# Eight-step attention blocks: the product with V in four places of two key tiles instead of seven

## The chip, the cores and the metric

The kernel runs on one core of a Trainium2 chip. The metric is the device time of one execution in microseconds (us). A core has TensorE (PE), VectorE (DVE), ScalarE (ACT) and GpSimd (POOL), each with a queue of its own that it works in order, and SyncE (SP), which here issues DMAs. Engines wait for one another by counting semaphores.

## The reference

Input is x, 8 graphs of 1024 nodes with 128 channels, and one adjacency of 1024 x 1024. Four layers follow each other, each as `x = layernorm(x + layer(x))`: an attention of a graph network, three products with the adjacency, two of them with batch norms, and as the last layer a masked attention with four heads of 32 channels. Only this last one concerns the change:

```python
qkv = (h @ W).reshape(Bn, Nn, 3, H, HEAD_DIM).transpose(2, 0, 3, 1, 4)
q, k, v = qkv[0], qkv[1], qkv[2]
mask = jnp.where(adj == 0, -jnp.inf, 0.0)
attn = jax.nn.softmax(jnp.einsum('bhid,bhjd->bhij', q, k) / np.sqrt(HEAD_DIM) + mask, axis=-1)
out = jnp.einsum('bhij,bhjd->bhid', attn, v)
```

## The kernel before

`layer3` works graph by graph. A graph has 32 steps: 8 row tiles of 128 nodes times 4 heads. Eight steps form a block, which has a pair of row tiles and all four heads; step st of a graph belongs to block st // 8, head st % 8 // 2 and row tile st % 2 of the pair. All four heads of a block are needed before its product with V can run, so that product runs eight steps later, spread over the steps of the next block. `walk` unrolls the steps of two graphs per turn of a hardware loop, the first and the last graph outside of it, and every engine has its own `step` function that issues its work for step st and for steps ahead and behind. The order on each engine is just the order of the calls in that function.

For step st the work goes like this:

- PE `scores` (L1455), issued three steps ahead: two products of 128 x 512 into one of two PSUM tiles pS.
- DVE `row_min` (L1576), issued two steps ahead: adds the mask, writes e_s and the row minimum, which frees pS.
- ACT `exponential` (L1524), issued one step ahead, with the sum of the row.
- PE `turn` (L1438): eight transposes, four into pE0 and four into pE1. Each of the two has one buffer and is waited for separately.
- `evacuate`: ACT copies pE0 into et (L1532); DVE copies pE1 (L1585), except in steps of `BOTH` (st % 4 == 1), where ACT copies it as well (L1536).
- PE `attend` (L1469), for the block before: one key tile takes four products, one for each head, of 128 x 256, that write 32 partitions each of one PSUM tile pV and accumulate over the eight key tiles. The trace counts each product twice, so a tile is x8 there. The first tile's call carries the waits, the last one's the signal.
- ACT `copy_sum` in step 7 of the block after (L1542), PE `turn_out` in the step after that (L1481), DVE `finish` one step later (L1591 to L1606), the layer norm's statistics on DVE in step 5 (L123, L127), and POOL's share and SP's store (L1361) behind those.

On PE the order inside a step is `turn`, `prepare`, `scores` three steps ahead, `turn_out`, `attend`.

In steps 10 to 13 and 20 to 23 `prepare` makes the next graph's operands through one PSUM tile p_prep: the transposed x in steps 10 and 11, K in 12 and 13, Q in 20 and 21, V in 22 and 23 (L1423, L1430, L1427). For K and Q, ACT writes the high part hi_s (L1520) and DVE the low part lo_s (L1568), and p_prep is free after the latter. SP then copies both parts into stacked operands by DMA, 16 for K in its step 14 (L1324, `stack_k`), behind the store of a finished block, and 16 for Q in each of steps 22 and 31 (L1328). ACT may write hi_s for Q only when the K copies have landed.

The dictionary `ATTEND` (L1283) says, by the offset of the step within the block, which key tiles `attend` issues there.

Of the kernel before, what the change touches and what calls it, by code (L numbers as in the profile page):

```python
# [241 lines left out]
def layer0(nc, x, adj, W, b_lin, b_out, keep):  # L242
# [13 lines left out]
    NP = len(PREP)  # L256
    ATTEND = (range(0, 3), range(3, NT))
    with ExitStack() as ctx:
# [60 lines left out]
        def _(pe):  # L319
# [43 lines left out]
            def attend(b, par, ib, tiles):  # L363

                if 0 in tiles:
                    done(pe, "et_done0", b * STEPS + 2 * ib + 2)
                    done(pe, "et_done1", b * STEPS + 2 * ib + 2)
                    if ib == 0:
                        done(pe, "x_left", b * NP + NP)
                    free(pe, "y_done", b * PAIRS + ib)  # L370
                for j in tiles:
                    last = nc.tensor.matmul(pV[:, 0, :], h_n[par][:, j, :], et[ib % 2][:, j, :], start=j == 0, stop=j == NT - 1)  # L372
                if NT - 1 in tiles:
                    last.then_inc(s["v_ps"], 1)
# [7 lines left out]
            def step(at, st):  # L382
# [8 lines left out]
                if behind := at(st - 2):  # L391
                    attend(behind[0], behind[1], behind[2] // 2, ATTEND[behind[2] % 2])

# [869 lines left out]
def layer3(nc, keep, out):  # L1263
# [16 lines left out]
    ORDER = list(PREP.values())  # L1280
    NP = len(ORDER)
    BOTH = range(1, STEPS, 4)
    ATTEND = {0: [0], 1: [1], 2: [2, 3], 3: [4], 4: [5], 5: [6], 6: [7]}  # L1283
    LOADS = 16 * 4 * NH
    with ExitStack() as ctx:
        m = Mem(nc, ctx, "l3")
# [120 lines left out]
        def _(pe):  # L1407
# [51 lines left out]
            def attend(b, par, ib, tiles):  # L1459

                if 0 in tiles:
                    done(pe, "et_done0", b * STEPS + 8 * ib + 8)
                    done(pe, "et_done1", b * STEPS + 8 * ib + 8)
                    if ib == 0:
                        done(pe, "x_left", b * NP + ORDER.index((V, 1)) + 1)
                    free(pe, "oT_done", b * PAIRS + ib)
                for j in tiles:
                    for h in range(NH):
                        last = nc.tensor.matmul(pV[h * HD:(h + 1) * HD, :], v_n[par][:, j, h * HD:(h + 1) * HD],  # L1469
                                                et[ib % 2][:, h, j, :], start=j == 0, stop=j == NT - 1)  # L1470
                if NT - 1 in tiles:
                    last.then_inc(s["v_ps"], 1)

            def turn_out(b, par, ib):
                done(pe, "oT_done", b * PAIRS + ib + 1)
                if not (isinstance(b, int) and b == 0 and ib == 0):
                    pe.wait_ge(s["turned_left"], b * PAIRS + ib)
                last_graph = isinstance(b, int) and b == NB - 1
                done(pe, "x_left", (b + 1) * NP + (0 if last_graph else sum(st < 8 * ib + 16 for st in PREP)))
                for i2 in range(2):  # L1480
                    last = nc.tensor.transpose(p_prep[:, i2 * P:(i2 + 1) * P], oT[:, ib % 2, i2 * P:(i2 + 1) * P], keep.ident[:])  # L1481
                last.then_inc(s["o_ps"], 1)

            def step(at, st):
# [6 lines left out]
                if (behind := at(st - 9)) and behind[2] % 8 == 7:  # L1491
                    turn_out(behind[0], behind[1], behind[2] // 8)
                if (behind := at(st - 8)) and behind[2] % 8 in ATTEND:
                    attend(behind[0], behind[1], behind[2] // 8, ATTEND[behind[2] % 8])

# [134 lines left out]
def graph_layers(nc, x, adj, L0_W, L0_b_lin, L0_b, L1_W1, L1_W2, L1_W3, L2_W1, L2_b1, L2_g1, L2_be1, L2_W2, L2_b2, L2_g2, L2_be2,  # L1630
                 L3_W, out):
    with ExitStack() as ctx:
        m = Mem(nc, ctx, "keep")
        keep = Keep()
        keep.x_all = m.sb("x_all", [P, NB * BC])
        keep.neg_a = m.sb("neg_a", [P, NT, N], BF16)
        keep.ident = m.sb("ident", [P, P])
        keep.ident_b = m.sb("ident_b", [P, P], BF16)
        keep.rows = m.sb("rows", [P, NT])
        keep.w_qkv = m.sb("w_qkv", L3_W.shape)  # L1640
        keep.has_edge = m.sb("has_edge", [P, NT])
        layer0(nc, x, adj, L0_W, L0_b_lin, L0_b, keep)
        with ExitStack() as graph:
            keep.a2t = Mem(nc, graph, "graph").sb("a2t", [P, NT, N], F32R)
            turn_adjacency(nc, keep)
            layer1(nc, L1_W1, L1_W2, L1_W3, keep)
            layer2(nc, L2_W1, L2_b1, L2_g1, L2_be1, L2_W2, L2_b2, L2_g2, L2_be2, L3_W, keep)
        layer3(nc, keep, out)
# [22 lines left out]
```

## Time and profile before

| | |
|---|---|
| median of three runs | 1573.17 us (1572.59 to 1579.14) |
| the profiled execution, span from first to last instruction | 1564.2 us |
| the profiled execution's own time | not listed beside its span |
| busy: PE, DVE, ACT, POOL | 1433.5, 1059.2, 928.9, 268.6 us |
| last layer in the trace, first transposes of a step to the end | 975.46 to 1564.2 us |

A busy time is the sum of the durations of an engine's instructions; for PE their ends are modelled and neighbours overlap, so the distance between starts tells more than a duration. Idle time of an engine matters only where another one waits for it.

### The profile page before, as it was taken

To read this page: it belongs to the slowest core of one execution; us is meant where nothing else is said; L and a number is where in the kernel's file an instruction comes from. 1 tells how busy PE (TensorE), PEld (TensorE's weight loads), DVE (VectorE), ACT (ScalarE), POOL (GpSimd) and SP (SyncE) were. 2 spreads that over 40 slices of the span, in tenths; PEclk is the share of its full clock that TensorE was granted. 3 is DMA by queue.
4 is the path that set the end of the run, shared out by engine and by line. 5 is a ranking of instruction groups with operands and counts; after the bars stand their busy time and mean duration, and the time that the engine had idled before them with its cause. 6 is when DMAs were issued, how large, how long until landed. Compare 5 with 4: busy or idle time off the path is not lost. (4 is left out here: it accounts for less than half of the span.)

```text
span 1564.2 us, 28123 instructions
## 1 busy us (share of the span) xinstructions
PE 1433.5 (92%) x9396; PEld 1096.3 (70%) x9396; DVE 1059.2 (68%) x2145; ACT 928.9 (59%) x1682; POOL 268.6 (17%) x406
## 2 busy tenths in 40 slices
PE   5999999979999999999499644999999999999997
PEld 4888888868888888888387432666666666666664
DVE  5988899833242333421677863888988898888896
ACT  3666666642141231411334865988888898888896
POOL 2244344310010000100540021011111111111112
PEclk9999999989999999999799765999999999999999
DMA  7000000000000000000000003322222323131310
GB/s 218 1 1 1 0 0 0 0 25 1 1 0 0 0 0 0 0 0 0 13 1 0 0 0 74 82 68 62 63 65 63 71 53 82 43 89 35 88 39 15
DMA packets 39940, 48.98 MB, mean 31 GB/s; under 512 B 8480, under 2 KB 26272, under 8 KB 39840
## 3 DMA queue, kind: packets, MB, share of 16 engines
q1 hardware_dynamic: 39456, 46.89, 12.3%
q8 instruction: 59, 0.97, 0.3%
q10 hardware_dynamic: 384, 0.79, 0.2%
q14 instruction: 41, 0.34, 0.1%
HBM read 9.90 MB, written 4.19 MB: 9 GB/s over the span
## 5 line engine op out<-in xcount | busy, mean ns | idle before, releaser
L1576 DVE CUSTOM_DVE_ANT_0 l_e_s<-l_pS,keep_neg_a 128x1024 f32<-128x1024 f32 x256 | 312.2, 1220 | 29.9 <-PE l_pS L1455 22.9
L1524 ACT ACTIVATE l_e_s<-l_e_s,l_rmin 128x1024 f32<-128x1024 f32 x256 | 296.2, 1157 | 18.6 <-DVE l_rmin L1576 17.9
L1438 PEld LDWEIGHTS l_pE<-keep_ident,l_e_s 128*128 128x128 f32 x2048 | 220.6, 141 | 108.4 <-issue 103.2
L1438 PE MATMUL l_pE<-keep_ident,l_e_s 128*128 128x128 f32 x2048 | 280.1, 280 | 7.1 <-issue 5.3
L679 PE MATMUL l_ps<-graph_a2t,l_n_hi 128*128 128x512 f32 x512 | 201.3, 393 | 4.4 <-DVE l_n_lo L802 4.4
L679 PE MATMUL l_ps<-graph_a2t,l_n_lo 128*128 128x512 f32 x512 | 200.5, 392 | 0.0
L1455 PE MATMUL l_pS<-l_k,l_q 128*128 128x512 f32 x512 | 192.7, 458 | 7.8 <-DMA l_q<-l_lo_s 7.8
L1532 ACT COPY l_et<-l_pE 128x512 f32<-128x512 f32 x256 | 149.8, 585 | 36.1 <-PE l_pE L1438 33.2
L1469 PE MATMUL l_pV<-l_et,l_v_n 128*32 128x256 f32 x2048 | 155.7, 389 | 0.0
L1585 DVE COPY l_et<-l_pE 128x512 f32<-128x512 f32 x192 | 132.3, 689 | 25.2 <-PE l_pE L1438 23.9
L140 POOL TENSOR_TENSOR l_ln_ve<-l_ln_mv,l_ln_consts 128x2 f32<-128x2 f32 x64 | 12.9, 202 | 691.1 <-DVE l_ln_mv L127 691.1
L423 ACT ACTIVATE l_e_s<-l_e_s,l_rmin 128x1024 f32<-128x1024 f32 x64 | 73.7, 1152 | 86.9 <-DVE l_rmin L523 86.7
L372 PE MATMUL l_pV<-l_et,l_h_n 128*128 128x256 f32 x512 | 120.9, 379 | 1.7 <-DVE l_y L537 1.7
L679 PEld LDWEIGHTS l_ps<-graph_a2t,l_n_hi 128*128 128x128 f32 x512 | 97.0, 189 | 24.4 <-issue 4.6
L809 DVE TENSOR_TENSOR l_f_lo<-l_ps,l_f_hi 128x512 fp32r<-128x512 f32 x48 | 32.6, 690 | 117.1 <-ACT l_f_hi L761 117.1
L679 PEld LDWEIGHTS l_ps<-graph_a2t,l_n_lo 128*128 128x128 f32 x512 | 97.0, 189 | 19.9
L372 PEld LDWEIGHTS l_pV<-l_et,l_h_n 128*128 128x128 f32 x512 | 96.7, 189 | 17.1 <-issue 2.1
L1469 PEld LDWEIGHTS l_pV<-l_et,l_v_n 128*32 128x32 f32 x2048 | 44.2, 108 | 79.7 <-issue 73.1
L1455 PEld LDWEIGHTS l_pS<-l_k,l_q 128*128 128x128 f32 x512 | 80.5, 193 | 22.3 <-issue 19.4
L761 ACT ACTIVATE l_f_hi<-l_ps 128x512 fp32r<-128x512 f32 x48 | 28.0, 595 | 107.7 <-PE l_ps L679 107.5
L511 DVE TENSOR_TENSOR l_t_s<-l_pS,keep_neg_a 128x1024 f32<-128x1024 f32 x64 | 78.0, 1219 | 18.0 <-PE l_pS L359 17.8
L523 DVE CUSTOM_DVE_ANT_0 l_e_s<-l_e_s,l_t_s 128x1024 f32<-128x1024 f32 x64 | 78.3, 1223 | 0.2 <-DVE l_e_s L518 0.2
(225 smaller groups left out, 2582.6 us busy)
## 6 DMA issues: line engine op xcount, KB each, us to landing
l_q<-l_hi_s SPq DMA_DIRECT2D x128, 64.0 KB, 2.0
l_q<-l_lo_s SPq DMA_DIRECT2D x124, 64.0 KB, 2.0
l_k<-l_hi_s SPq DMA_DIRECT2D x56, 128.0 KB, 2.4
l_k<-l_lo_s SPq DMA_DIRECT2D x56, 128.0 KB, 2.5
keep_x_all<-in_x SPq DMA_DIRECT2D x8, 512.0 KB, 7.1
l_a_f<-in_adj SPq DMA_DIRECT2D x8, 512.0 KB, 10.1
out_x<-l_y SPq DMA_DIRECT2D x32, 128.0 KB, 1.8
l_k<-l_k SPq DMA_DIRECT2D x12, 128.0 KB, 2.8
```

Of the source, the lines that this page charges most:

```text
L372: last = nc.tensor.matmul(pV[:, 0, :], h_n[par][:, j, :], et[ib % 2][:, j, :], start=j == 0, stop=j == NT - 1)
L423: nc.scalar.activation(e_s[:, st % 4, :], e_s[:, st % 4, :], ACT.Exp, bias=rmin[:, st:st + 1], scale=-1.0, accum_out=rsum[:, st:st + 1]).t ...
L511: nc.vector.tensor_tensor(t_s[:, st % 4, :], pS[st % 2][:].rearrange("p a b -> p (a b)"), keep.neg_a[:, st, :], ALU.mult).then_inc(s["t_do ...
L523: nc.vector.tensor_tensor_reduce(out=e_s[:, st % 4, :], in0=e_s[:, st % 4, :], in1=t_s[:, st % 4, :], scale=1.0, scalar=3e38, op0=ALU.add, ...
L679: last = nc.tensor.matmul(bank(job)[:], v[:, at:at + P], keep.a2t[:, t, n * BANK:(n + 1) * BANK], start=t == 0 and k == 0, stop=t == NT - ...
L1438: last = nc.tensor.transpose(pE[k][:, j * P:(j + 1) * P], e_s[:, st % 4, (4 * k + j) * P:(4 * k + j + 1) * P], keep.ident[:])
L1455: last = nc.tensor.matmul(pS[st % 2][:, k, :], q4[:, h, at:at + P], k4[par][:, h, k * BANK:(k + 1) * BANK], start=True, stop=True)
L1469: last = nc.tensor.matmul(pV[h * HD:(h + 1) * HD, :], v_n[par][:, j, h * HD:(h + 1) * HD], et[ib % 2][:, h, j, :], start=j == 0, stop=j == ...
L1524: nc.scalar.activation(e_s[:, st % 4, :], e_s[:, st % 4, :], ACT.Exp, bias=rmin[:, st:st + 1], scale=-1.0, accum_out=rsum[:, st // 8, st % ...
L1532: nc.scalar.copy(et[ib % 2][:, h, 0:4, i2 * P:(i2 + 1) * P], pE[0][:].rearrange("p (j i) -> p j i", i=P))\
L1576: nc.vector.tensor_tensor_reduce(out=e_s[:, st % 4, :], in0=pS[st % 2][:].rearrange("p a b -> p (a b)"), in1=keep.neg_a[:, 2 * ib + i2, :] ...
L1585: nc.vector.tensor_copy(et[ib % 2][:, h, 4:8, i2 * P:(i2 + 1) * P], pE[1][:].rearrange("p (j i) -> p j i", i=P))\
```

## The change

`ATTEND` has four entries of two key tiles each instead of seven entries. Nothing else is edited; the tiles, their order and their sum are the same.

```diff
-    ATTEND = {0: [0], 1: [1], 2: [2, 3], 3: [4], 4: [5], 5: [6], 6: [7]}
+    ATTEND = {0: [0, 1], 2: [2, 3], 4: [4, 5], 6: [6, 7]}
```

## Rows read from the trace of the kernel before

**Rows 1.** Page, section 1: busy time, share of the span and instructions of each engine.

```profile
PE 1433.5 (92%) x9396; PEld 1096.3 (70%) x9396; DVE 1059.2 (68%) x2145; ACT 928.9 (59%) x1682; POOL 268.6 (17%) x406
```

**Rows 2.** Stretches: window, busy us and count by engine, granted clock, DMA share, GB/s.

```profile
1200.00:1300.00 100.00, 100.00 (x856) 64.44 (x849) 88.02 (x178) 88.17 (x161) 14.53 (x26) 1.00 0.23 53
```

**Rows 3.** Timeline, PE, plain block: start us, us, engine, line, operation, out<-in, shapes, count.

```profile
1265.60 1.11 PE L1438 MATMUL l_pE<-keep_ident,l_e_s 128*128 128x128 f32 x8
...
1267.90 1.09 PE L1438 MATMUL l_pE<-keep_ident,l_e_s 128*128 128x128 f32 x8
...
1269.96 1.09 PE L1438 MATMUL l_pE<-keep_ident,l_e_s 128*128 128x128 f32 x8
...
1271.45 1.07 PE L1469 MATMUL l_pV<-l_et,l_v_n 128*32 128x256 f32 x16
1272.45 1.09 PE L1438 MATMUL l_pE<-keep_ident,l_e_s 128*128 128x128 f32 x8
...
1273.94 0.64 PE L1469 MATMUL l_pV<-l_et,l_v_n 128*32 128x256 f32 x8
1274.51 1.09 PE L1438 MATMUL l_pE<-keep_ident,l_e_s 128*128 128x128 f32 x8
...
1280.69 1.09 PE L1438 MATMUL l_pE<-keep_ident,l_e_s 128*128 128x128 f32 x8
...
1282.12 1.11 PE L1438 MATMUL l_pE<-keep_ident,l_e_s 128*128 128x128 f32 x8
```

**Rows 4.** Timeline, DVE, steps 7, 0 and 1; in brackets idle time and releaser.

```profile
1281.82 0.69 DVE L1585 COPY l_et<-l_pE 128x512 f32<-128x512 f32 x1 [0.18 <-PE l_pE L1438]
...
1283.62 0.69 DVE L1585 COPY l_et<-l_pE 128x512 f32<-128x512 f32 x1
1284.22 1.22 DVE L1576 CUSTOM_DVE_ANT_0 l_e_s<-l_pS,keep_neg_a 128x1024 f32<-128x1024 f32 x1
...
1285.36 0.20 DVE L1591 RECIPROCAL l_rinv<-l_rsum 128x8 f32<-128x8 f32 x1
...
1286.97 1.22 DVE L1576 CUSTOM_DVE_ANT_0 l_e_s<-l_pS,keep_neg_a 128x1024 f32<-128x1024 f32 x1
```

**Rows 5.** Timeline, ACT, copies in steps 7 and 1 and an exponential.

```profile
1281.38 0.59 ACT L1532 COPY l_et<-l_pE 128x512 f32<-128x512 f32 x1 [0.29 <-PE l_pE L1438]
...
1285.10 0.59 ACT L1532 COPY l_et<-l_pE 128x512 f32<-128x512 f32 x1
1285.58 0.59 ACT L1536 COPY l_et<-l_pE 128x512 f32<-128x512 f32 x1
1286.06 1.16 ACT L1524 ACTIVATE l_e_s<-l_e_s,l_rmin 128x1024 f32<-128x1024 f32 x1
```

**Rows 6.** Timeline, PE: step 12 of two graphs, steps 21 and 22 of the first.

```profile
1219.79 1.09 PE L1438 MATMUL l_pE<-keep_ident,l_e_s 128*128 128x128 f32 x8
...
1240.94 1.09 PE L1438 MATMUL l_pE<-keep_ident,l_e_s 128*128 128x128 f32 x8
1241.87 1.08 PE L1430 MATMUL l_p_prep<-l_xT,keep_w_qkv 128*128 128x512 f32 x2
...
1243.92 1.09 PE L1438 MATMUL l_pE<-keep_ident,l_e_s 128*128 128x128 f32 x8
...
1440.60 1.09 PE L1438 MATMUL l_pE<-keep_ident,l_e_s 128*128 128x128 f32 x8
```

**Rows 7.** Timeline, SP's DMA issues: K loads of the same two graphs.

```profile
1228.17 2.45 SPq L1324 DMA_DIRECT2D l_k<-l_hi_s  x4
...
1235.85 2.67 SPq L1324 DMA_DIRECT2D l_k<-l_lo_s  x4
...
1448.98 2.44 SPq L1324 DMA_DIRECT2D l_k<-l_hi_s  x4
```

**Rows 8.** Timeline, ACT and DVE: preparations of Q in steps 20 and 21.

```profile
1240.45 0.60 ACT L1520 ACTIVATE l_hi_s<-l_p_prep 128x512 fp32r<-128x512 f32 x1 [1.15 <-DMA l_k<-l_lo_s]
...
1243.67 0.69 DVE L1568 SCALAR_TENSOR_TENSOR l_lo_s<-l_p_prep,l_hi_s 128x512 fp32r<-128x512 f32 x1
```

**Rows 9.** Waits, 980 to 1540 us: who <- whom: us in total, times, longest.

```profile
ACT l_hi_s L1520 <- DMA l_k<-l_lo_s: 10.3, 6, 2.3
```

## The prediction

> **What bounds the kernel now.** I read the page first, then stretches, then the timeline of one engine at a time. The page [rows 1] has TensorE (PE) busy for 92% of a span of 1564.2 us. The stretches [rows 2] say the same of the last layer: in 1200 to 1300 us PE is busy for all of the 100 us, VectorE (DVE) for 88.0 and ScalarE (ACT) for 88.2, at a granted clock of 1.00, the 2.4 GHz level. So PE sets the pace of this layer, and the two others have 12% in hand. That average is what the change spends, so the rest goes by steps.
>
> A step of the last layer begins with eight transposes, so its length is the distance from one transpose group to the next. In a block of eight steps without preparation [rows 3] step 0, which also turns a finished block, takes 1267.90 - 1265.60 = 2.30; a step with one key tile 1269.96 - 1267.90 = 2.06; step 2, with two tiles, 1272.45 - 1269.96 = 2.49; step 7, with none, 1282.12 - 1280.69 = 1.43. The block takes 1282.12 - 1265.60 = 16.52.
>
> **The change on PE.** No instruction is added or removed: 32 products with V per block before, 32 after. Tile 1 comes one step earlier, beside tile 0 in step 0; tiles 4 and 6 come one step later, beside 5 in step 4 and 7 in step 6; steps 1, 3 and 5 now hold none, as step 7 before. The waits stand at the first tile of a block and the signal at its last, as before, in the same steps. No DMA moves. What may go is what a place costs beyond its tiles. From the lengths: a first tile adds 2.06 - 1.43 = 0.63, a second in the same place only 2.49 - 2.06 = 0.43. So a place costs 0.20 by itself. The rows inside the steps agree: from the first product to the next transposes it is 1272.45 - 1271.45 = 1.00 with two tiles and 1274.51 - 1273.94 = 0.57 with one, 0.43 for the second. Three places fewer give 0.60 per block, and the block becomes 15.92: 2.73 + 1.43 + 2.49 + 1.43 + 2.49 + 1.43 + 2.49 + 1.43.
>
> The page TensorEngine Tiling (Array Packing) of the Trainium skill, section Tiling Modes, Key Properties, says that changing the tiling mode drains the engine; the products use 128x32 and everything around them 128x128, so a place has two such changes. Read as two drains of 0.20 each, it would give 0.40 for a place and 37 us for 31 blocks of three places; the rows do not agree, since the 0.20 is the whole difference between a first and a second tile and has both edges in it.
>
> **Whether DVE and ACT can follow.** Half of the transposed tile, pE0, is copied out by ACT, the other, pE1, by DVE (by ACT in steps 1 and 5); both have one buffer, so the next step's transposes wait for the copies. In the old short step 7 DVE's copy starts 1281.82 - 1280.69 = 1.13 after the transposes and takes 0.69, to 1.82; the next second half is due at 1.43 + 0.43 = 1.86. ACT's starts at 0.69 (1281.38), takes 0.59, and ends at 1.28 against 1.43 [rows 3 to 5]. So a short step is possible, with 0.04 to spare on DVE; three new ones need the engines free at the right moment. I set up the queue for a plain block, PE steps starting at 0, 2.73, 4.16, 6.65, 8.08, 10.57, 12.00, 14.49. DVE, from [rows 4] (copy 1284.22 - 1283.62 = 0.60, row minimum 1285.36 - 1284.22 = 1.14): copy of step 7 from -0.30, row minimum, copy, row minimum, free at 3.2. The finish of a pair of row tiles takes 1286.97 - 1285.36 = 1.61, to 4.8; row minimum, copy, row minimum end at 7.7. The copy of short step 3 is due at 6.65 + 1.13 = 7.78: on time by less than 0.1. In the second half of the block there is one short step with a DVE copy, step 7, and the short work of the statistics in place of the finish, so it has more in hand. ACT has 0.48 per copy (1285.58 - 1285.10) and 1.16 per exponential [rows 5]. In steps 1 and 5 it makes both copies, from 0.69 and 1.17 to 1.76, inside the 1.86. Its exponentials end before the copies are due: at 2.8 against 3.42 in step 1, 7.2 against 7.35 in step 3, 10.8 against 11.3 in step 5. I take 0.05 per block as lost to these meetings; the bounds are 0 and, if DVE's finish takes 0.2 longer in every block, 0.2. A plain block gains 0.55.
>
> There are 17 plain blocks: block 0 of seven graphs (no product runs in block 0 of the first), block 3 of eight, and blocks 1 and 2 of the last graph, which prepares nothing. 17 x 0.55 = 9.4 us.
>
> **The seven graphs that prepare the next one (steps 8 to 23).** Steps 8 to 11: +0.43 - 0.63 + 0 - 0.63 = -0.83, step 10 having two tiles already. From step 12 on, something else holds the time. The K loads that follow the preparation of K start at 1228.17, which is 8.38 behind the transposes of step 12 (1219.79), and their last four issues run until 1235.85 + 2.67 = 1238.52; in the last of the seven graphs it is 1448.98 - 1440.60 = 8.38 again [rows 6, 7]. ScalarE's next write of hi_s, for Q, waits for their landing until 1240.45 (idle 1.15 behind a DMA) [rows 8]; the waits have this six times, 10.3 us in all, up to 2.3 [rows 9]. PE's second Q product then waits for DVE's lo_s before it may use p_prep again, and all that is queued behind it on PE waits too. K's start hangs on step 12 by a chain that the change does not touch (lo_s, row minimum, statistics, GpSimd's normalisation, the store ahead of K on SP's queue), so in six graphs the second Q product, call its start P, stays where it is after step 12: the 0.17 that steps 12 to 20 would give (four second tiles, 4 x 0.43, less three places with their tile, 3 x 0.63) goes into a longer wait. The first graph has no such wait, and its 0.17 I leave out.
>
> Behind P (1241.87 here) step 21 has no tile: -0.63. But step 22 then starts at P + 1.42 rather than P + 2.05 (1243.92), and its V preparation, some 0.93 later (as the Q one behind 1240.94), needs DVE's lo_s: it starts at P + 1.80 (1243.67) [rows 8], takes 0.69, and some 0.1 passes until PE goes on, P + 2.59. PE is there at 2.35 and loses 0.24; behind it wait the V preparation, the scores and the products of step 22, and DVE's next row minimum but one. Step 22 has a second tile, +0.43; step 23 already had none. Sum +0.04. Per graph -0.83 + 0.04 = -0.79, of which I take 0.05 off for DVE, which comes late to step 15 behind the second K preparation: 7 x 0.74 = 5.2 us. The bounds are 0.6 and 1.0 per graph. The Q loads for the next graph, issued behind step 22, are waited for nowhere in these graphs.
>
> The products of the very last block run behind the last transposes with nothing between them: no gain. **Sum** 9.4 + 5.2 = 14.6 us. The trace's span is 1564.2, so 1549.6 after. The execution's own time is not shown beside its span; the median of the three runs, 1573.17, lies 9.0 above the span, I take that for what lies around it, and the time is 1558.6.
>
> **The rivals.** *Late copies, slower.* The page TensorEngine Tiling (Array Packing) of the Trainium skill, Performance Considerations, PSUM Bottleneck, warns that copies out of PSUM may become the bound once the products are fast, and advises sharing them between ScalarE and VectorE, as is done here. As a mechanism of this kernel: at each new short step (1, 3, 5) the copy starts d late, and PE loses d - 0.04 there; at d = 0.24 the gain of 0.20 is gone. At d = 0.35 (a third of a row minimum in front of the copy each time) 31 blocks x 3 x 0.11 = 10 us slower, 1583. For it: DVE's 88.0 us of work stay the same in a shorter stretch, it has under 0.1 in hand at step 3, and its 12% idle is spent in waiting for PE, which does not all come back. Against it: the old step 7 shows the short step working right behind a full queue, and steps 1 and 5 use ACT's copies. *The same on step 3 alone*, at d = 0.3 because the finish (1.61) is sometimes longer: 24 blocks lose 0.26, a gain of 8 or so, 1565. *The loads hold more.* If the K loads' start followed something ahead of step 8, the 0.83 would go too: 5.8 less, 1564.4; against it stands the same 8.38 in two graphs far apart. *No effect*: the 0.20 belongs to each tile, time 1573; the two-tile step speaks against it. *More*: no meeting costs anything and the V preparation finds lo_s in time: 31 x 0.6 = 18.6, 1554.6.
>
> **How the numbers follow.** Forecast, 1555 to 1563: 0.64. Step 3 late or loads hold more, 1563 to 1568: 0.17. No effect: 0.04. Slower by late copies: 0.10. More than forecast, under 1555: 0.05. A difference under 0.5%, 7.9 us, is not told from none in this kernel. Faster by that (under 1565.3) holds 0.64 + 0.05 + 0.10 of the second case: 0.79; within it 0.07 + 0.04: 0.11; slower 0.10. Range 1555 to 1568.
>
> **What would show it.** PE steps of a plain block at 2.73, 1.43, 2.49, 1.43, 2.49, 1.43, 2.49, 1.43; each block's products in four groups of 16; a longer wait of hi_s for the K loads (about 0.6 more per graph) and a new wait of the V preparation for lo_s. Short steps of 1.6 or more, with transposes released by a copy, would prove the forecast wrong.

## The result and the profile after

The first comparison gave 1548.49 us (1546.91 to 1550.42) against 1574.26 us, a ratio of 0.9841 with a 95% interval of 0.9816 to 0.9865. Two later ones, with more runs of the kernel before, gave 0.9853 (0.9826 to 0.9880) and 0.9865 (0.9838 to 0.9891). The kernel became 22 to 26 us faster, not 14.6, and 1548.5 lies 6.5 us below the range of the prediction.

The page after. PE is again busy for 92% of its span:

```profile
span 1545.6 us, 28123 instructions
...
PE 1415.1 (92%) x9396; PEld 1106.4 (72%) x9396; DVE 1052.1 (68%) x2145; ACT 926.6 (60%) x1682; POOL 267.7 (17%) x406
```

The own time of this execution is known: 1547.39 us, 1.8 above its span.

The timeline of PE in a plain block of the last graph, to be read beside [rows 3] (only transposes and products with V are copied):

```profile
1470.48 1.11 PE L1438 MATMUL l_pE<-keep_ident,l_e_s 128*128 128x128 f32 x8
...
1472.21 1.07 PE L1469 MATMUL l_pV<-l_et,l_v_n 128*32 128x256 f32 x16
1473.21 1.09 PE L1438 MATMUL l_pE<-keep_ident,l_e_s 128*128 128x128 f32 x8
...
1474.63 1.06 PE L1438 MATMUL l_pE<-keep_ident,l_e_s 128*128 128x128 f32 x8
...
1477.10 1.09 PE L1438 MATMUL l_pE<-keep_ident,l_e_s 128*128 128x128 f32 x8
1478.52 1.11 PE L1438 MATMUL l_pE<-keep_ident,l_e_s 128*128 128x128 f32 x8
...
1481.03 1.09 PE L1438 MATMUL l_pE<-keep_ident,l_e_s 128*128 128x128 f32 x8
1482.45 1.07 PE L1438 MATMUL l_pE<-keep_ident,l_e_s 128*128 128x128 f32 x8
...
1484.92 1.09 PE L1438 MATMUL l_pE<-keep_ident,l_e_s 128*128 128x128 f32 x8
1486.35 0.89 PE L1438 MATMUL l_pE<-keep_ident,l_e_s 128*128 128x128 f32 x6
```

The distances between transpose groups are 2.73, 1.42, 2.47, 1.42, 2.51, 1.42, 2.47 and 1.43, together 15.87 where the prediction had 15.92. Every product group is x16. All three new short steps have the length of the old one.

Each block measured from the start of its first transposes to the start of the next block's, the two traces compare as follows (us; the 13.5 us behind the last transposes are the same in both):

| | before | after | saved | forecast |
|---|---|---|---|---|
| block 0 of seven graphs | 115.50 | 113.26 | 2.2 | 3.9 |
| block 3 of seven graphs | 120.63 | 115.06 | 5.6 | 3.9 |
| blocks 1 to 3 of the last graph | 47.52 | 45.77 | 1.8 | 1.7 |
| blocks 1 and 2 of the seven graphs that prepare | 277.08 | 269.57 | 7.5 | 5.2 |
| block 0 of the first graph | 14.55 | 14.44 | 0.1 | 0 |
| all ahead of the layer's first transposes | 975.46 | 974.02 | 1.4 | 0 |
| span | 1564.2 | 1545.6 | 18.6 | 14.6 |

Not all of the 18.6 is the change: over all fourteen traces of this case, with the change and without it, the layer's first transposes come anywhere from 974.0 to 977.1 us, so the 1.4 us ahead of the layer say nothing of it.

Three questions were open. Is a place as such what costs? What is the rest of the gain, the 7.2 of 25.8 us that the two traces do not show? And how far can the places be put together?

### The profile page after: what moved, and what is told of

Same layout as the page of the kernel before. It is cut to its first block and busy times, and to the rows that moved or that the text cites. A ratio compares the mean times of both kernels' runs of the same rounds, so it can differ in the third digit from the quotient of the medians.

```text
span 1545.6 us, 28123 instructions
## 1 busy us (share of the span) xinstructions
PE 1415.1 (92%) x9396; PEld 1106.4 (72%) x9396; DVE 1052.1 (68%) x2145; ACT 926.6 (60%) x1682; POOL 267.7 (17%) x406
## 5 line engine op out<-in xcount | busy, mean ns | idle before, releaser
L1469 PE MATMUL l_pV<-l_et,l_v_n 128*32 128x256 f32 x2048 | 136.4, 385 | 0.0
L1469 PEld LDWEIGHTS l_pV<-l_et,l_v_n 128*32 128x32 f32 x2048 | 53.7, 109 | 61.7 <-issue 38.0
## 6 DMA issues: line engine op xcount, KB each, us to landing
l_a_f<-in_adj SPq DMA_DIRECT2D x8, 512.0 KB, 10.4
```

## The experiments

Each ran beside the kernel before on the same chip. "Plain" is, as in the prediction, a block in which nothing is prepared for the next graph.

### The two kernels again

No edit.

> The kernel before against itself, for the size of the noise and for what lies between the span of a profiled execution and its own time. Theory 'the 9.0 us around the span was no such thing': own time less span is about 1.8, as in the kernel after (1547.39 less 1545.6), and the timed executions of before are simply longer ones than the profiled one; spans in the list from 1564 to 1577. Rival 'the timed executions have something around the span that a profiled one lacks': spans all near 1564, times near 1573. Ratio 1.000 within 0.2% in both.

Measured: 1571.82 us, ratio 1.0008 (0.9992 to 1.0023), twelve executions from 1568.03 to 1577.37. The profiled one took 1569.95 with a span of 1568.2, again 1.8 between them, and its neighbours' spans are 1.7 to 1.9 below their times too. The first theory holds: there were no 9.0 us around the span. With 1.8 the profiled execution of before, span 1564.2, took about 1566.0, less than any of these twelve.

> The changed kernel once more. If a difference of 25 us is real, the ratio is 0.984 again; if the 18.6 us between the two traces is the whole of it, 0.988. The steps of its plain blocks come out at 2.73, 1.42, 2.46, 1.42, 2.5, 1.42, 2.47, 1.42 again.

Measured: 1547.43 us, ratio 0.9853 (0.9826 to 0.9880), so it lies between the two values, and 0.988 is at the very edge of the interval. The steps came out as before: 2.72, 1.43, 2.46, 1.42, 2.50, 1.43, 2.47, 1.42 in the last graph's first block.

> The changed kernel a third time, beside the kernels of this call on one chip. The ratio to before is 0.985 within 0.003.

Measured: 1550.00 us, 0.9865 (0.9838 to 0.9891), on another chip.

### More places, same steps

```diff
+                if (behind := at(st - 8)) and behind[2] % 8 in ATTEND:
+                    attend(behind[0], behind[1], behind[2] // 8, ATTEND[behind[2] % 8][:1])
                 if ahead := at(st + 3):
                     scores(*ahead)
...
-                    attend(behind[0], behind[1], behind[2] // 8, ATTEND[behind[2] % 8])
+                    attend(behind[0], behind[1], behind[2] // 8, ATTEND[behind[2] % 8][1:])
```

> The changed kernel with the same tiles in the same steps, but one tile of each pair ahead of the scores and one behind them: eight places per block. Theory 'a place costs 0.20 by itself': long steps 0.20 longer, short steps still 1.42, a plain block at 15.87 + 0.8 = 16.7, the kernel some 31 x 0.8 = 25 us slower than the changed one, about level with before. Rival 'what counts is in which steps PE has tiles, since the copies by DVE and ACT then wait less': steps as in the changed kernel, the time within 5 us of it.

Measured: 1583.96 us, ratio 1.0104 (1.0063 to 1.0146), 36.5 us over the changed kernel on the same chip. The timeline of PE, in a long step and the short one ahead of it:

```profile
1276.99 1.09 PE L1438 MATMUL l_pE<-keep_ident,l_e_s 128*128 128x128 f32 x8
1277.84 0.71 PE L1455 MATMUL l_pS<-l_k,l_q 128*128 128x512 f32 x2
1278.42 1.06 PE L1438 MATMUL l_pE<-keep_ident,l_e_s 128*128 128x128 f32 x8
1279.41 0.64 PE L1469 MATMUL l_pV<-l_et,l_v_n 128*32 128x256 f32 x8
1279.98 0.73 PE L1455 MATMUL l_pS<-l_k,l_q 128*128 128x512 f32 x2
1280.64 0.64 PE L1469 MATMUL l_pV<-l_et,l_v_n 128*32 128x256 f32 x8
1281.21 1.09 PE L1438 MATMUL l_pE<-keep_ident,l_e_s 128*128 128x128 f32 x8
```

The short step is 1.43 still, the long one 1281.21 - 1278.42 = 2.79 in place of 2.47. The same products in the same step cost 0.32 more because they stand in two groups. So a place costs by itself, whatever the copies do, and the rival falls. The size was not 0.20: between transposes and scores a group costs more than behind the scores. From the transposes' start to the scores it is 1.56 with a group. Without one it is 0.85 where products stood ahead of the transposes, as at 1276.99, but 0.82 where only scores did, as in the changed kernel's long steps, and that is the step to compare with: 0.74 for one tile, against 0.63 behind the scores. Less the 0.43 of a second tile this is 0.31 for the place, which leaves 0.01 of the 0.32.

Would any group of products cost this, or is it this tile shape? The trace of the kernel before can tell, for `prepare` and `turn_out` put groups of full 128x128 tiles into the same steps. Step 23 of graph 3 (graphs counted from 0), with the V preparation between transposes and scores:

```profile
1246.88 1.09 PE L1438 MATMUL l_pE<-keep_ident,l_e_s 128*128 128x128 f32 x8
1247.81 1.06 PE L1427 MATMUL l_p_prep<-keep_w_qkv,l_xT 128*128 128x128 f32 x8
1248.62 0.71 PE L1455 MATMUL l_pS<-l_k,l_q 128*128 128x512 f32 x2
```

The eight products of 128 columns make that step 2.29 in place of 1.42, 0.87 more. The four transposes of x make step 11 2.50 in place of 2.06, 0.44 more, and the two transposes of `turn_out` make step 0 2.30 in place of 2.06, 0.24 more. That is 0.11 for each of eight or four and 0.12 for each of two, so a full-tile group has next to nothing (0.03 at most) beyond its products, while a 128x32 group has 0.22 to 0.31. The cost goes with the 128x32 groups.

### One place fewer

```diff
-    ATTEND = {0: [0, 1], 2: [2, 3], 4: [4, 5], 6: [6, 7]}
+    ATTEND = {0: [0, 1], 2: [2, 3], 3: [4], 4: [5], 5: [6], 6: [7]}
```

> One place fewer than before: tiles 0 and 1 in step 0, 2 and 3 in step 2, then one each in steps 3 to 6. Theory 'a place costs about 0.20 by itself, whichever goes': plain blocks 0.2 shorter than before (16.3), 31 x 0.2 = 6 us faster than before. Rival 'the gain came from the alternation of long and short steps': under 2 us.

Measured: 1563.38 us, ratio 0.9943 (0.9924 to 0.9962), 8.2 us faster than before. Plain blocks take 16.27 or 16.28 where no turn of the hardware loop precedes them, so 0.23 for one place; over 31 blocks that is 7 us. The changed kernel's 0.65 for three places is nearly the same, 0.22 each. A mere alternation is not needed.

### Three places and two places

```diff
-    ATTEND = {0: [0, 1], 2: [2, 3], 4: [4, 5], 6: [6, 7]}
+    ATTEND = {0: [0, 1, 2], 3: [3, 4, 5], 6: [6, 7]}
```

> Three places: tiles 0 to 2 in step 0, 3 to 5 in step 3, 6 and 7 in step 6. By places alone 0.2 less per block than the changed kernel (15.65), 6 us faster than it. By DVE's queue: two short steps in a row behind the finish of a pair, where the copy of step 2 is due at 5.70 while DVE is free only at 6.0: a stall of some 0.3 per block, and the time within 3 us of the changed kernel, either way.

Measured: 1571.23 us, ratio 0.9998 (0.9987 to 1.0009). It gives back the whole gain, where a time within 3 us of the changed kernel was expected. A plain block takes 16.53: steps of 3.19, 1.43, 2.10, 2.89, 1.43, 1.61, 2.46, 1.43. The third and the sixth have no products either, and would be 1.43 if PE set them. The timeline of PE shows what held the third (step 2, transposes at 1499.79):

```profile
1499.79 1.06 PE L1438 MATMUL l_pE<-keep_ident,l_e_s 128*128 128x128 f32 x8
1501.89 1.06 PE L1438 MATMUL l_pE<-keep_ident,l_e_s 128*128 128x128 f32 x8 [0.58 <-ACT l_et L1532]
```

and that of ACT, in the same stretch:

```profile
1499.06 0.59 ACT L1532 COPY l_et<-l_pE 128x512 f32<-128x512 f32 x1 [1.01 <-PE l_pE L1438]
1499.54 0.59 ACT L1536 COPY l_et<-l_pE 128x512 f32<-128x512 f32 x1
1500.02 1.16 ACT L1524 ACTIVATE l_e_s<-l_e_s,l_rmin 128x1024 f32<-128x1024 f32 x1
...
1501.16 0.58 ACT L1532 COPY l_et<-l_pE 128x512 f32<-128x512 f32 x1
```

The next transposes need pE0 empty, and ACT comes to it only at 1501.16, behind step 1's two copies and an exponential: 1501.16 - 1499.06 = 2.10, which is the step's length. Behind a step with one copy it is 0.48 + 1.14 = 1.62, the sixth step. The expectation had looked at DVE's queue; ACT's was the bound. The idle 1.01 us in front of the first copy shows why the average misleads: ACT was ahead, but it cannot copy a tile before PE has written it.

```diff
-    ATTEND = {0: [0, 1], 2: [2, 3], 4: [4, 5], 6: [6, 7]}
+    ATTEND = {0: [0, 1, 2, 3], 4: [4, 5, 6, 7]}
```

> Two places: tiles 0 to 3 in step 0, 4 to 7 in step 4, and three steps without products behind each. By places alone 0.4 less per block than the changed kernel, 13 us faster. By the copies: a step with row minimum and copy takes DVE 1.75 against PE's 1.42, so each run of short steps loses 0.4 or more: the changed kernel's time or up to 15 us more, with transposes released by a copy of DVE or ACT.

Measured: 1581.07 us, ratio 1.0054 (1.0038 to 1.0071), 31 to 34 us above the changed kernel's two medians (1550.00 and 1547.43), far over the bound of 15. Plain blocks take 17.15: 3.54, 1.43, 2.10, 1.61, 3.33, 1.42, 2.10, 1.62. Both halves run into the same two lengths of ACT, 2.10 and 1.61. The changed kernel has no two short steps in a row, and every long step gives ACT the time back: 2.10 + 1.62 = 3.72 in a pair of steps against PE's 1.42 + 2.47 = 3.89.

### The place ahead of the scores

```diff
+                if (behind := at(st - 8)) and behind[2] % 8 in ATTEND:
+                    attend(behind[0], behind[1], behind[2] // 8, ATTEND[behind[2] % 8])
                 if ahead := at(st + 3):
                     scores(*ahead)
...
-                if (behind := at(st - 8)) and behind[2] % 8 in ATTEND:
-                    attend(behind[0], behind[1], behind[2] // 8, ATTEND[behind[2] % 8])
```

> The changed kernel with both tiles of a place ahead of the scores in place of behind them; still four places. From the split kernel's rows: 0.99 from the transposes to the first product in place of 0.64 - 0.43 = 0.21 behind the scores, so long steps 0.1 to 0.15 longer, 12 to 18 us slower than the changed kernel. Rival 'a place costs the same wherever it stands': the same time as the changed kernel, and then the 0.33 per extra place of the split kernel is not explained by where its second place stood.

Measured: 1581.46 us, ratio 1.0059 (1.0038 to 1.0080), 31 us over the changed kernel on the same chip, where 12 to 18 were expected. Long steps without other work are 2.57 in place of 2.47, as worked out, though the short steps behind them are 1.37 in place of 1.42, so a pair without waits is only 0.05 longer. But the blocks are not as worked out: two of the last graph's plain ones take 16.98, 1.1 longer, and step 3 alone 1.80 in place of 1.42. DVE's timeline ahead of that step:

```profile
1501.20 0.69 DVE L1585 COPY l_et<-l_pE 128x512 f32<-128x512 f32 x1
1502.74 1.23 DVE L1576 CUSTOM_DVE_ANT_0 l_e_s<-l_pS,keep_neg_a 128x1024 f32<-128x1024 f32 x1 [0.85 <-PE l_pS L1455]
...
1503.89 0.20 DVE L1591 RECIPROCAL l_rinv<-l_rsum 128x8 f32<-128x8 f32 x1
...
1505.19 1.22 DVE L1576 CUSTOM_DVE_ANT_0 l_e_s<-l_pS,keep_neg_a 128x1024 f32<-128x1024 f32 x1
1506.33 0.69 DVE L1585 COPY l_et<-l_pE 128x512 f32<-128x512 f32 x1
1506.93 1.22 DVE L1576 CUSTOM_DVE_ANT_0 l_e_s<-l_pS,keep_neg_a 128x1024 f32<-128x1024 f32 x1
```

The scores now come 1.2 us later in a long step (2.00 behind the transposes in place of 0.82), the row minimum in front of the finish waits 0.85 for them, and DVE has nothing to do meanwhile. It then runs without a gap into step 3 and is late with its copy. ACT's exponential waits 0.55 for the late row minimum, so ACT's copy of pE0 is late too, and step 4's transposes wait for it. This is the prediction's first rival, late copies, made to happen by another cause. So it is not shown what the place alone costs there beyond the 0.10 per long step.

### The K loads ahead of the store

```diff
-                if (behind := at(st - 15)) and behind[2] % 8 == 7:
-                    store(behind[0], behind[2] // 8)
                 if st == 14 and (later := at(st + STEPS)):
                     stack_k(later[0], later[1])
+                if (behind := at(st - 15)) and behind[2] % 8 == 7:
+                    store(behind[0], behind[2] // 8)
```

On the changed kernel:

> The changed kernel with the K loads ahead of the store in SP's step 14, so that they no longer wait for GpSimd's normalisation. Theory 'in six graphs the K loads hold hi_s of Q and with it step 21': they start some 2 us earlier, no wait of hi_s for a K load is left over 0.8, step 21 is 2.26 in all seven graphs (in the changed kernel's trace 2.26, 2.31, 3.24, 2.26, 2.79, 2.26, 3.02), 2 to 3 us less than the changed kernel. Rival 'the loads take their time and not the start': no difference.

Measured: 1547.99 us, 0.9854 (0.9828 to 0.9880), against 1547.43 for the changed kernel beside it. The loads start 6.63 behind step 12 in place of 8.31, and step 21 is 2.25 or 2.26 in all seven graphs, so the mechanism is there, but no gain could be told. In three graphs hi_s still waits some 0.6 longer than in the others, but nobody waits for it.

On the kernel before:

> The kernel before with the K loads ahead of the store. In the two traces of before, step 21 waits 3.7 and 6.3 us in all for the K loads. Theory 'this wait is a part of the time of before and of its spread': step 21 at 2.92 in all seven graphs, 4 to 6 us faster than before, a narrower spread; the change of places is then worth 18 to 19 us against this kernel. Rival: the same time as before.

Measured: 1566.09 us, ratio 0.9963 (0.9949 to 0.9977), 5.5 us less than before, and executions from 1563.12 to 1567.34 where those of before go from 1565.04 to 1576.25 (7 and 18 executions). Step 21 is 2.92 in all seven graphs. The theory holds.

Both once more, on one chip with the changed kernel:

> The kernel before with the K loads ahead of the store, on the same chip as the next one. Again 5 to 6 us faster than before, step 21 at 2.92 in every graph.

Measured: 1565.21 us, 0.9965 (0.9950 to 0.9980), 6.7 us faster than the 1571.94 of before.

> The changed kernel with the K loads ahead of the store. Theory 'the change gives 17 to 18 us by its steps, and the rest of the measured 23 to 25 is that the step-21 wait shrank from some 5 us to 2': against the kernel before with the same edit it is 17 to 18 us faster (against before 0.985), and against the changed kernel 0 to 2 us. Rival 'the rest is something else that the change does': 23 us faster than the kernel before with the same edit.

Measured: 1547.32 us, 0.9845 (0.9819 to 0.9871). Against the kernel before with the same edit that is 17.9 us, against the changed kernel (1550.00) 2.7. So the 21.9 us between before and after on this chip are 17.9 with the K loads out of the way and 4.0 that go with a shorter wait for them (6.7 in the one, 2.7 in the other). The rival, 23 us without the wait, falls. How much of the 21.9 is the wait is known only to some 3 us: on the other chip the same edit made the changed kernel 0.6 slower and not 2.7 faster. In the traces, step 21 waits 3.7 and 6.3 us in all before, and 2.3, 2.3 and 1.8 after, a difference of 1.4 to 4.5. This version's median is the lowest here, but its interval overlaps that of the changed kernel.

## Why the prediction missed

**The sum's start: wrong, 7.2 us.** The prediction took the 9.0 us between the span of one execution and the median of three for what lies around the span. 1.8 lie there. The other 7.2 are time that a typical execution of before spends inside the program and the profiled one, a quick one, did not. The changed kernel does not have them: its profiled execution took 1547.39, 1.1 less than its median. From 1564.2 + 1.8 less 14.6 the forecast would have been 1551.4, 3 us from the result, but still below the stated range. The range had no place for this term: its lower end had only mechanisms of the layer. The whole miss, 1558.6 - 1548.5 = 10.1 us, is these 7.2 and the 4.0 by which the two spans differ more than was worked out (18.6 against 14.6), less that 1.1.

Told from the medians, the same miss is a gain that was set too small, 14.6 against 21.9 to 25.8. In the third comparison 4.0 of the 21.9 go with the K loads' wait, which the prediction had growing, and 17.9 do not. What else is in the 7.2 stays open. And the two spans came within 4.0 of the sum partly by luck: 1.4 of the 18.6 lie ahead of the layer and 0.9 in pauses of the hardware loop.

**A place costs 0.20: right in kind, a tenth small.** It is 0.23 with one place fewer and 0.22 each with three fewer. The remaining bit lies in the long steps, 2.46 or 2.47 where the old two-tile step had 2.49. In block 3 the saving was 0.66 (16.44 to 15.77 or 15.79).

**Nothing lost by moving the copies: right in the steady blocks, wrong at the start of a loop turn.** The 0.05 per plain block was not lost: the blocks behind another block of the same turn show 1.42 or 1.43 in each short step. But block 0 gained 2.2 us and not 3.9. Its loss is in graphs 1, 3 and 5, the first ones of a turn of the hardware loop. The timeline of PE in step 3 of graph 5, the step's transposes in two halves:

```profile
1335.61 0.66 PE L1438 MATMUL l_pE<-keep_ident,l_e_s 128*128 128x128 f32 x4
1336.71 0.66 PE L1438 MATMUL l_pE<-keep_ident,l_e_s 128*128 128x128 f32 x4 [0.44 <-DVE l_et L1585]
```

The second half waits for DVE's copy of the step before. Step 3 is 1.67, 1.93 and 2.34 in these three blocks and 1.42 or 1.43 in all others; steps 2 of graph 3 and 1 of graph 5 lose 0.18 each. DVE is late for two reasons. In all three graphs the finish takes 1.91 from the start of its first instruction to the next row minimum, in place of 1.67 in graphs 2, 4 and 6 and the 1.61 of [rows 4], and that alone makes graph 1 late by 0.24. In graphs 3 and 5 DVE's first row minimum of the graph also comes 0.40 and 0.80 later behind the pause than in the graphs without one. The long finish stood in the trace of before, in graph 1, where no short step was near to suffer from it:

```profile
1048.53 0.20 DVE L1591 RECIPROCAL l_rinv<-l_rsum 128x8 f32<-128x8 f32 x1
...
1050.44 1.22 DVE L1576 CUSTOM_DVE_ANT_0 l_e_s<-l_pS,keep_neg_a 128x1024 f32<-128x1024 f32 x1
```

The queue that the prediction set up used the finish of one block for all, and left less than 0.1 in hand. So the second rival, late on step 3 alone because the finish is sometimes longer, came true, in three blocks rather than 24. Block 3 gained more than forecast in return: 0.9 of its 5.6 us are shorter pauses at the two turns of the loop (4.17 and 4.23 before, 3.86 and 3.60 after), which differ from execution to execution.

**The seven graphs: the chain right, the wait of the wrong sign.** The K loads start 8.31 to 8.33 behind step 12 (8.38 before), as the prediction said. PE, SP and ACT in graph 2 after, in order of time, beside [rows 6 to 8]:

```profile
1137.14 1.03 PE L1438 MATMUL l_pE<-keep_ident,l_e_s 128*128 128x128 f32 x8
...
1145.45 2.46 SPq L1324 DMA_DIRECT2D l_k<-l_hi_s  x4
...
1153.03 3.75 SPq L1324 DMA_DIRECT2D l_k<-l_lo_s  x4
...
1158.67 0.60 ACT L1520 ACTIVATE l_hi_s<-l_p_prep 128x512 fp32r<-128x512 f32 x1 [2.34 <-DMA l_k<-l_lo_s]
...
1160.05 1.13 PE L1430 MATMUL l_p_prep<-l_xT,keep_w_qkv 128*128 128x512 f32 x2 [0.72 <-DVE l_lo_s L1568]
```

In this graph hi_s waits longer than before (2.34 against 1.71). Over the six graphs it does not, and the forecast sign of some 0.6 more for each is not there; the wait after is that of [rows 9]:

```profile
ACT l_hi_s L1520 <- DMA l_k<-l_lo_s: 10.3, 6, 2.3
```

PE's own wait in step 21 became shorter: it adds up to 3.7 us in the first trace of before and 6.3 in the second, and to 2.3 in each of the two first traces after. In graphs 1, 3 and 5 it is under 0.1. The prediction had it grow by 0.17 a graph and took the duration of the loads as given. But the 16 load issues take 10.1 to 10.3 us in graphs 1, 3 and 5, where they took 10.4 to 11.4 in the six graphs of the first trace of before. The issues are not the whole of it: in graph 6 after they take 10.07, yet hi_s starts 2.9 behind the last of them in place of 1.9 to 2.0, and PE waits 0.76. Why issues and landings differ is not settled: in the split kernel, with two places and with the loads moved in the changed kernel the issues take 10.0 to 10.1 in nearly every graph, with the loads moved in the kernel before up to 11.9, so it depends on what they meet.

With the wait left out (3.7 before, 2.3 after) the blocks 1 and 2 of the seven graphs gained 6.1 us where 5.2 were forecast: steps 8 to 11 alone gave 0.90 a graph in place of 0.83.

**The V preparation waits for lo_s: right.** The wait is new and was not there before:

```profile
PEld l_p_prep L1427 <- DVE l_lo_s L1568: 2.4, 7, 0.4
```

That is 0.34 in each of seven graphs where 0.24 was worked out, and step 22 is 3.66 to 3.72 against 3.63. Step 15, short behind the second K preparation, is 1.66: 0.23 late, and 0.05 was allowed.

**The rivals.** The slower one did not come, and the experiments show its edge: it is ACT, not DVE, that stops two short steps in a row. The page TensorEngine Tiling (Array Packing) of the Trainium skill, Performance Considerations, PSUM Bottleneck, says that copies out of PSUM may become the bottleneck. The trace with three places agrees: ACT comes to pE0 again only after 2.10 us where PE's short step takes 1.42, and the gain is gone. The same page of the Trainium skill, Tiling Modes, Key Properties, says that changing the tiling mode drains the engine. The traces agree in that only the 128x32 groups cost something by themselves (0.22 behind the scores, 0.31 ahead of them), but no run separates a drain from whatever else such a group costs.

## What to carry to other kernels

Where a few products with a smaller tile shape stand between full-size work, count the groups beside the products: here each 128x32 group costs 0.22 us by itself, and a group of full tiles next to nothing. Group them until the engine that empties PSUM would meet two short steps in a row, and find that point from the longest run of its queue between two copies (2.10 us here), not from its mean load. Take a stage that repeats, like the finish here, at its longest in the trace and not at one sample, where the margin is thin. And before a sum of stages is set against a median, ask how far the profiled execution lies from that median; the wait for the K loads differed by 2.6 us between two executions of the kernel before.

## What was not expected of the hardware

A group of 128x32 products costs more between transposes and scores (0.74 us for one tile) than between scores and transposes (0.63), and a group of full 128x128 tiles costs nearly nothing beyond its products (0.03 us at most). In the changed kernel the transposes take 0.82 to the next scores where only scores stand ahead of them, and 0.85 where products do. The 16 loads of K took 10.03 us at the least and 12.42 at the most to issue, with the same bytes. The kernel before owes much of its spread (1564.6 to 1578.4 in the last comparison) to the wait for them: with the loads moved ahead it is 1563.3 to 1569.7.
